# A transformer layer with a gated response: start-up loads reordered, one gather split over two DMA queues, the last batch's end in two halves

## The edit

In the start-up part SyncE's queue issues the mask of batch 1 earlier (behind x of batch 1 instead of behind the bias of batch 0), the two small q and k biases ahead of the weights wq and wk, the second bias tile of batch 1 (1 MB) behind the spills of batch 1, and wo and uvT behind the gather of batch 1. GpSimd converts the mask of batch 1 before body 0 instead of at its head. The Gram matrices (`gs_gram` on TensorE, `gs_begin` on VectorE) move from ahead of body 0 to a place inside it. For batch 1, SyncE gathers the stack rows of the even heads only, and ScalarE's queue gathers those of the odd heads, at two places of `body(0)`.

At the end, the last batch's down projection, transposes, reduction, response, sum and store are done for each half of 128 positions by itself, in PSUM banks of their own, with the end of batch 2 interleaved. For this batch the hidden state is no longer split in a high and a rest part for the reduction: it is multiplied in plain float32.

```diff
@@ -91,6 +91,9 @@
 def copied(heads, b, h):
 
     return len(heads) * b + sum(1 for k in heads if k <= h)
+
+
+STACK_PARTS = [((0, 2), (2, 1)), ((0, 1), (1, 2))]
...
@@ -204,6 +207,11 @@
         z_ps, t_ps = bank[6][:, S:2 * S], bank[5][:, 0:D]
         gs_ps = bank[6][0:2 * R, S:S + R]
 
+
+        last_hid = [tiles2(4)[:, 0], tiles2(0)[:, 0]]
+        last_hidT = [tiles2(7), tiles2(1)]
+        last_z = [bank[2][:, 0:P], bank[6][:, S:S + P]]
+        last_r = [tiles2(5)[:, 0], tiles2(4)[:, 0]]
...
@@ -313,8 +322,8 @@
                 sp.wait_ge(s_spill[t], 16 * 2 * b)
                 if b >= 3:
                     sp.wait_ge(s_qk, H // 2 * (b - 1))
-                for j in range(2):
-                    for at, parts in ((0, 2), (2, 1)) if t == 0 else ((0, 1), (1, 2)):
+                for j in range(1 if b == 1 else 2):
+                    for at, parts in STACK_PARTS[t]:
                         rows = slice(HD * (4 * j + at), HD * (4 * j + at + parts))
                         sp.dma_start(f32(stack[rows, b % 2, t]).rearrange("p m n -> p (m n)"), stack_rows(b, t, parts, j)).then_inc(s_stack[b % 2], 16)
...
@@ -322,6 +331,7 @@
             for qt in range(QT):
                 load_first_heads(qt)
             load_x01(sp, 1)
+            load_mask(1)
             for dst, src in loads_v:
                 sp.dma_start(dst, src).then_inc(s_load_v, 16)
             for qt in range(QT):
@@ -329,14 +339,11 @@
             for dst, src in loads_uv:
                 sp.dma_start(dst, src).then_inc(s_load_uv, 16)
             load_bias_tile(0, 1, 0)
-            for dst, src in ((wq[:], columns(Wq)), (wk[:], columns(Wk)), (bqk[:, 0], bq), (bqk[:, 1], bk)):
+            for dst, src in ((bqk[:, 0], bq), (bqk[:, 1], bk), (wq[:], columns(Wq)), (wk[:], columns(Wk))):
                 sp.dma_start(dst, src).then_inc(s_load_qk, 16)
             load_bias_tile(0, 1, 1)
-            load_mask(1)
-            for dst, src in loads_late:
-                sp.dma_start(dst, src).then_inc(s_load_late, 16)
             load_x(2)
-            load_bias(1, 0)
+            load_bias_tile(1, 0, 0)
 
             def body(b):
                 if b + 3 < B:
@@ -348,10 +355,16 @@
                 if b + 1 < B:
                     for t in range(2):
                         spill(b + 1, t)
+                    if b == 0:
+                        load_bias_tile(1, 0, 1)
                     for t in range(2):
                         gather(b + 1, t)
                 if b == 0:
+                    for dst, src in loads_late[:1]:
+                        sp.dma_start(dst, src).then_inc(s_load_late, 16)
                     load_bias(1, 1)
+                    for dst, src in loads_late[1:]:
+                        sp.dma_start(dst, src).then_inc(s_load_late, 16)
                 elif b < B - 1:
                     sp.wait_ge(s_tp, H * b)
                     load_bias(b + 1, 1)
@@ -374,9 +387,14 @@
...
             sp.wait_ge(s_pv, NG * B)
-            run_batches(1, B + 2, body2)
-            for par in range(2):
-                sp.wait_ge(s_out[par], 16 * B // 2)
+            run_batches(1, B + 1, body2)
+            last = B - 1
+            for t in range(QT):
+                sp.wait_ge(e_fin, t + 1)
+                sp.dma_start(out[last, t * P:(t + 1) * P], fin[:, last % 2, t]).then_inc(e_out, 16)
+            sp.wait_ge(s_out[0], 16 * B // 2)
+            sp.wait_ge(s_out[1], 16 * (B // 2 - 1))
+            sp.wait_ge(e_out, 16 * QT)
...
         @block.gpsimd
@@ -479,9 +497,10 @@
             mask_values(0)
             inv_std(1)
             normalise_x(1)
+            mask_values(1)
 
             def body(b):
-                if b + 1 < B:
+                if 1 <= b < B - 1:
                     mask_values(b + 1)
                 for place in GS_PLACES:
                     if place == "p" and b == B - 1:
@@ -765,6 +784,8 @@
                 if prep:
                     xT_out(b + 1)
                 reduce_head(b, 4)
+                if b == 0:
+                    gs_begin()
                 gs_rows(b, "a")
                 reduces(b, (5, 6))
                 if prep:
@@ -833,10 +854,10 @@
...
             reduces(first, (2,))
-            gs_begin()
             dve.wait_ge(s_sin, 2)
             nc.vector.tensor_scalar(modh[:], modt[:], 0.25, 0.25, ALU.mult, ALU.add)
             nc.vector.memset(pooled[:], 0.0)
+            nc.vector.memset(pooled_last[:], 0.0)
...
 
             def gate_hidden(b):
                 dve.wait_ge(s2_h1p, b + 1)
-                nc.vector.scalar_tensor_tensor(h1[:], bank[6][:, 0:GW], 1.0 / S, gb1[:], ALU.mult, ALU.add).then_inc(s2_h1, 1)
+                source = bank[3] if b == B - 1 else bank[6]
...
+
+            def last_hid_out(t):
+
+                dve.wait_ge(e_down, t + 1)
+                dve.wait_ge(s2_yb, B)
+                dve.wait_ge(s2_fin, B - 2)
+                nc.vector.tensor_tensor(hid[:, last % 2, t], last_hid[t], yb[:, last % 2, t], ALU.add).then_inc(e_hid, 1)
+
+            def last_z_rest(t):
+
+                dve.wait_ge(e_zh, t + 1)
+                cols = slice(t * P, (t + 1) * P)
+                nc.vector.tensor_tensor(zs[2 * R:4 * R, cols], last_z[t][2 * R:4 * R], f32(zs[2 * R:4 * R, cols]), ALU.subtract).then_inc(e_zl, 1)
+
+            def last_rsp_out(t):
+
+                dve.wait_ge(e_r, t + 1)
+                dve.wait_ge(s2_fin, B - 1)
+                nc.vector.tensor_tensor(rsp[:, t], last_r[t], cb[:], ALU.add).then_inc(e_rs, 1)
+
+            def last_fin_out(t):
+
+                dve.wait_ge(e_rs, t + 1)
+                dve.wait_ge(s2_str, B)
+                dve.wait_ge(s_out[last % 2], 16 * (B // 2 - 1))
+                nc.vector.scalar_tensor_tensor(fin[:, last % 2, t], rsp[:, t], strg[:, last % 2:(last % 2) + 1], hid[:, last % 2, t], ALU.mult, ALU.add).then_inc(e_fin, 1)
...
-            run_batches(1, B + 2, body2)
+            run_batches(1, B, body2)
+
+            hidT_rest(B - 2)
+            gT_rest(last, 3)
+            gate_hidden(B - 2)
+            gate_sum(B - 2)
+            last_hid_out(0)
+            z_rest(B - 2)
+            strength(B - 2)
+            rsp_out(B - 2)
+            last_z_rest(0)
+            fin_out(B - 2)
+            last_hid_out(1)
+            last_rsp_out(0)
+            gate_hidden(last)
+            gate_sum(last)
+            last_z_rest(1)
+            strength(last)
+            last_fin_out(0)
+            last_rsp_out(1)
+            last_fin_out(1)
...
@@ -1125,8 +1193,12 @@
                 copy_pT(b, 5)
                 exp_head(b, 8)
                 copy_pT(b, 6)
+                if b == 0:
+                    gather_odd(b + 1, 0)
                 pv_out(b, 0)
                 exp_head(b, 9)
+                if b == 0:
+                    gather_odd(b + 1, 1)
                 exp_head(b, 10)
                 copy_pT(b, 8)
                 exp_head(b, 11)
@@ -1149,6 +1221,13 @@
                 if b == B - 1:
                     hT_out(0)
                 copy_pT(b, 15)
+
+            def gather_odd(b, t):
+
+                act.wait_ge(s_spill[t], 16 * 2 * b)
+                for at, parts in STACK_PARTS[t]:
+                    rows = slice(HD * (4 + at), HD * (4 + at + parts))
+                    act.dma_start(f32(stack[rows, b % 2, t]).rearrange("p m n -> p (m n)"), stack_rows(b, t, parts, 1)).then_inc(s_stack[b % 2], 16)
 
...
-            run_batches(1, B + 2, body2)
+            run_batches(1, B, body2)
+
+            def last_hidT_out(t):
+
+                act.wait_ge(e_hidp, t + 1)
+                act.wait_ge(s2_hidl, B - 1)
+                for c in range(DC):
+                    ins = nc.scalar.activation(hidT[:, c, t * P:(t + 1) * P], last_hidT[t][:, c, 0:P], ACT.Copy, accum_out=pooled_last[:, t, c:c + 1])
+                ins.then_inc(e_hidT, 1)
+
+            def last_z_high(t):
+
+                act.wait_ge(e_zp, t + 1)
+                act.wait_ge(s2_r, B - 1)
+                nc.scalar.activation(zs[:, t * P:(t + 1) * P], last_z[t], ACT.Copy).then_inc(e_zh, 1)
+
+            gT_high(last, 3)
+            z_high(B - 2)
+            gate2(B - 2)
+            last_hidT_out(0)
+            last_z_high(0)
+            last_hidT_out(1)
+            last_z_high(1)
+            gate2(last)
 
...
@@ -1426,7 +1528,6 @@
             scores(first, 1)
             project_v(first)
             x_back(first)
-            gs_gram()
...
@@ -1445,6 +1546,7 @@
                 transposes(b, 0)
                 scores(b, 2)
                 if b == 0:
+                    gs_gram()
                     x_transpose(1)
                     pe.wait_ge(s_v, 1)
                 transposes(b, 1)
...
+            def last_down(t, fs):
+
+                if t == 0:
+                    pe.wait_ge(s2_hid, B - 1)
+                else:
+                    pe.wait_ge(s2_ua, u_done(True, last, 0))
+                for f in fs:
+                    if t == 0 and f % 2 == 0:
```

(68 more changed lines are left out.)

## What the kernel has to compute

```python
q, k, v = heads(x @ Wq + bq), heads(x @ Wk + bk), heads(x @ Wv + bv)   # x = LN(src)*(1+scale)+shift
scores = einsum("bhqd,bhkd->bhqk", q / sqrt(HEAD_DIM), k) + attention_bias
probs = softmax(where(src_mask, -inf, scores))
x = x + (merge(probs @ v) @ Wo + bo)
h = LN(x) * g2 + beta2
x = x + gelu2(h @ W1 + b1) @ W2 + b2            # gelu2(z) = z * sigmoid(1.702 z)

U_o, V_o = gram_schmidt(U), gram_schmidt(V)     # 32 columns, one after the other
basis = U_o @ V_o.T
pooled = x.mean(axis=1)
strength = sigmoid(relu(pooled @ gate_w1.T + gate_b1) @ gate_w2.T + gate_b2) * sigmoid(score)
feats = (x @ basis) @ basis.T[:, :32]
out = x + strength * (feats @ resp_w.T + resp_b + safety_bias)
```

## The kernel as it stood

| what | value |
|---|---|
| time, median of 3 runs | 243.34 us (243.25 to 247.06) |
| profiled execution | 242.88 us |
| span of its slowest core | 241.1 us (the cores: 230.6 to 241.1) |
| PE, TensorE matmul, busy | 207.9 us, 86% of the span |
| DVE, VectorE | 150.3 us, 62% |
| ACT, ScalarE | 138.4 us, 57% |
| POOL, GpSimd | 111.4 us, 46% |
| mean granted TensorE clock of the slowest core | 0.946 of full speed |
| DMA queue of SyncE | 31.64 MB, 48.8% of 16 engines' span |

### Profiler output for the unedited kernel

The page is one execution under the profiler, slowest core; times in us unless marked ns, Lnnn a source line. Parts: engine busy times, 40 slices in busy tenths (PEclk is TensorE's granted clock), DMA queues, the critical chain, the costliest instruction groups (busy, mean ns, idle before and its releaser), DMA issues.

```text
span 241.1 us, 4742 instructions; the slowest of 8 cores (230.6 to 241.1 us)
## 1 busy us (share of the span) xinstructions
PE 207.9 (86%) x1536; PEld 160.8 (67%) x1536; DVE 150.3 (62%) x520; ACT 138.4 (57%) x325; POOL 111.4 (46%) x308
## 2 busy tenths in 40 slices
PE   6989679798999989999899858879769899997961
PEld 6975457555675657667566435559669789996940
DVE  0547552556676854867566379956566675978353
ACT  2301353329987297874888826977956494656120
POOL 1132104777576783767444778787875200200000
PEclk9979999779999999999999998999997999999975
DMA  3876979998994999828999300000000000101011
GB/s 89 218 200 129 262 224 341 338 192 132 332 349 147 201 174 349 282 88 215 140 326 365 102 0 1 3 3 0 1 0 4 0 0 3 45 3 44 0 44 44
DMA packets 29560, 32.46 MB, mean 135 GB/s; under 512 B 5184, under 2 KB 26912, under 8 KB 28960
## 3 DMA queue, kind: packets, MB, share of 16 engines
q1 hardware_dynamic: 28832, 31.64, 48.8%
q10 hardware_dynamic: 704, 0.53, 0.8%
HBM read 27.97 MB, written 4.19 MB: 133 GB/s over the span
## 4 chain that ended last, share of the span: by engine, by line
PE 39%; POOL 19%; SPq 13%; DMA 8%; issue 8%; DVE 7%; ACT 4%; POOLq 0%; ACTq 0%; DVEq 0%
PE bank L1531 9%; PE bank L1518 6%; PE bank L1308 5%; POOL gab L407 4%; DMA stack<-qk_d 4%; DMA mk<-in_mask 4%; POOL gd L401 3%; PE bank L1335 3%; SPq L333 3%; PE bank L1279 2%; PE bank L1293 2%; PE bank L1363 2%; SPq L330 2%; SPq L326 2%; POOL gde L403 2%
## 5 line engine op out<-in xcount | busy, mean ns | idle before, releaser
L1010 ACT ACTIVATE ring<-ring,nmax 128x256 f32<-128x256 f32 x128 | 56.1, 502 | 21.6 <-DVE nmax L624 21.6
L624 DVE CUSTOM_DVE_ANT_0 ring<-bank,ring 128x256 f32<-128x256 f32 x128 | 46.3, 407 | 5.8 <-PE bank L1293 5.4
L1308 PE MATMUL bank<-ident,ring 128*128 128x128 f32 x256 | 41.7, 288 | 4.1 <-ACT pT L1015 3.4
L1308 PEld LDWEIGHTS bank<-ident,ring 128*128 128x128 f32 x256 | 28.6, 144 | 15.8 <-ACT pT L1015 7.9
L1015 ACT ACTIVATE pT<-bank 128x512 f32<-128x512 f32 x52 | 30.5, 591 | 9.6 <-PE bank L1308 9.6
L401 POOL TENSOR_TENSOR gd<-grow,expo 64x1 f32<-64x1 f32 x32 | 18.9, 590 | 20.9 <-DVE grow L541 20.5
L1518 PE MATMUL bank<-hT_parts,w_high 128*128 128x256 f32 x128 | 25.1, 295 | 1.6 <-DVE hT_parts L753 1.6
L1279 PE MATMUL bank<-maskb,identb 128*128 128x512 bf16 x64 | 19.2, 381 | 4.5 <-DVE nmax L624 4.4
L1518 PEld LDWEIGHTS bank<-hT_parts,w_high 128*128 128x128 f32 x128 | 20.5, 197 | 2.9 <-DVE hT_parts L753 2.0
L407 POOL TENSOR_TENSOR gab<-gde,expo 64x1 f32<-64x1 f32 x31 | 19.7, 634 | 2.6
L1531 PE MATMUL bank<-w_high,gT_high 128*128 128x256 f32 x64 | 18.9, 295 | 2.0 <-DVE gT_rest L864 2.0
(11 more groups left out here) (175 smaller groups left out, 445.7 us busy)
## 6 DMA issues: line engine op xcount, KB each, us to landing
ring<-in_fside SPq DMA_DIRECT2D x14, 1024.0 KB, 12.2
stack<-qk_d SPq DMA_DIRECT2D x12, 256.0 KB, 6.7
ring<-in_fside SPq DMA_DIRECT2D x4, 512.0 KB, 11.3
w<-in_W SPq DMA_DIRECT2D x2, 1024.0 KB, 13.8
qk_d<-qk_high SPq DMA_DIRECT2D x6, 256.0 KB, 2.8
qk_d<-qk_low SPq DMA_DIRECT2D x6, 256.0 KB, 2.1
stack<-qk_d SPq DMA_DIRECT2D x12, 128.0 KB, 6.6
xt<-in_x SPq DMA_DIRECT2D x4, 256.0 KB, 8.2
```

Of the source, the lines that this page charges most:

```text
L624: nc.vector.tensor_tensor_reduce(out=v, in0=score_ps[h % HG][:, qt], in1=v, scale=-1.0, scalar=ROW_MAX_NEG, op0=ALU.add, op1=ALU.min, accu ...
L1010: nc.scalar.activation(v, v, ACT.Exp, bias=nmax[:, b % 2, h, qt:qt + 1], scale=-1.0).then_inc(s_exp, 1)
L1308: ins = nc.tensor.transpose(tp_ps[h % 2][:, kt, qt * P:(qt + 1) * P], ring[:, slot, qt, h % CH, kt * P:(kt + 1) * P], ident[:])
```

## Expected

In body 0, neither TensorE nor bias loads alone set the pace; TensorE waits for q/k weights and biases, then batch 1's mask holds VectorE. Front 2.9 + end 1.9 = 4.8 us; 243.34 - 4.8 = 238.5 us, range 235.5 to 241.5.

## Measured

The edit cost 0.96% of the run time.

The changed kernel takes 245.94 us (median of 5 runs, 244.93 to 251.57), the kernel before 243.43 us beside it. The ratio is 1.0096, with a 95% interval of 1.005 to 1.0142: about 1% slower.

The account below looks back on a forecast made before the run.

Parts of the forecast that it names:

- The front of TensorE's work: Body 0, first q projection to batch 1's fill: 24.7 us nears 20.3; at most 5.4 us gained, 2.9 expected after stack wait.
- The stack of batch 1: Ahead of batch 1's scores: TensorE waits about 2.5 us; ScalarE's gather issues about 5 us ahead, takes 6.6 us to land.
- strongest way to the other side: Batch 1's stack or second bias tile lands some 8 us late: 246 us; slower by over 2% had chance 0.04.
- The later bodies: Bodies after body 0: linked through buffers and Gram-Schmidt steps, they should shift as a whole; no separate size given.
- The end: Last batch's down projection to store: dropped hidT split and halved steps, less added TensorE work, net gain about 1.9 us.
- the split that goes: Last batch's reduction: without the high and rest split of hidT, the chain loses 0.64 + 0.70 = 1.34 us.
- halved steps: Last batch's end: about five steps of 0.7 us are halved, gaining 1.75 us.
- work put between the downs: Last batch's end: TensorE does the first half's steps between parts of the second down projection, costing an estimated 1.2 us.

## Review

### Why the prediction was wrong

The forecast was 238.5 us; the kernel before took 243.43 us and the changed one 245.94 us, slower where a gain was forecast. The main cause is that the rows of batch 1's stack came later than TensorE could use them: from the issue of the first row to the landing of the last, the gather took 17.0 us in the mean of the cores instead of 12.4 us.

**The front of TensorE's work: right in its mechanism.** The prediction said that with the mask of batch 1 early and the Gram matrices out of the way, body 0 would come near the 20.3 us that body 1 takes from its first q projection to the next fill. On the slowest core of the changed kernel it took 52.98 - 31.77 = 21.2 us, where the slowest core of before took 24.7 us. Over the 8 cores the fill ahead of batch 1 comes 3.84 us earlier, of at most 5.4 us forecast. The traces bear the mask out: among the 16 cores of the kernel before and of the one with the halved end alone, the stretch took 20.9 to 22.4 us on the five whose mask was converted ahead of the first q projection, and 23.5 to 26.3 us on the other eleven. The Gram matrices stood ahead of body 0 on all of these, and no run moves them alone, so their move is not shown to give anything. What the prediction read as waiting was mostly slower work. These are body 1 of before on core 3, then body 0 of the changed kernel on core 1 (length, busy us of PE and the other engines, then granted clock, DMA share and GB/s):

```profile
69.97:90.26 20.29, 19.05 (x150) 13.01 (x149) 13.40 (x55) 13.85 (x32) 15.06 (x46) 1.00 0.84 192
```

```profile
31.77:52.98 21.21, 19.09 (x139) 12.70 (x137) 14.46 (x62) 13.37 (x31) 15.64 (x46) 1.00 0.85 216
```

In body 0 of before on core 3, TensorE was busy for 22.21 us at a granted clock of 0.86. Over the 8 cores, 1.74 us of the 2.96 us that the stretch lost were busy time of TensorE.

**The stack of batch 1: this step failed, and it is the main cause.** The prediction took TensorE's wait for these rows, which are spilled to DRAM and gathered back, as 2.5 us, from one gather's median landing of 6.6 us and some 5 us between ScalarE's issue of the last rows and the scores. The wait was 4.67 us in the mean of the cores. ScalarE issued its last row 6.8 us before TensorE was ready for it, but the row took 11.4 us to land, and it landed last on all 8 cores, 2.6 us behind SyncE's last. So the landing was mis-sized; already in the kernel before, the last row to land took 9.3 us. The spills did go out 3.04 us earlier, but the way from the last spill to the first product on the stack grew from 14.9 to 18.4 us, and the first product came at 58.65 us instead of 58.19 us. The front's gain was lost there to the last microsecond.

The reason is what the DMA engines carried ahead of the rows and beside them. From the first row's issue to the last landing their busy share was 0.95 in the kernel before and 0.99 in the changed one, in the mean of the cores, but 3.5 MB moved in that time instead of 2.1 MB, with the rows themselves 1.6 MB in both. The kernel before had shown full engines, 0.99 over body 0 of its slowest core, a row that the prediction did not look at.

The second bias tile, put behind the spills, and the rows of the odd heads, issued late by ScalarE beside wo and the next bias, each had a part in it. With the tile alone put back the wait was 3.60 us; with all rows on SyncE's queue alone 3.97 us; with both put back 2.76 us, the gather took 12.1 us with 2.0 MB moved, and the kernel took 0.9952 (0.9915 to 0.9988) of the time of the kernel before, where the whole change took 1.0096 (1.005 to 1.0142). So, by the ratios of two sets of runs, these two moves together turn a gain of half a per cent into a loss of one. What a megabyte of bias does not take from the rows, it takes from the spills: with both put back the last spill took 5.3 us to land instead of 2.9 us, and the first row went out 4.1 us behind that spill's issue instead of 1.4 us.

The prediction named a late stack as its strongest way to the other side, at 246 us for rows that land 8 us late. By its own terms that sum is 243.34 - 5.4 - 1.9 + 8 = 244.0 us, so it is luck that 246 us lies near the measured time: the rows were 4.67 us late, and the rest came from the clock and the later bodies.

**The clock behind the wait: not in the sum.** The prediction counted the wait as idle time only. When TensorE had stood for 4.19 us on the slowest core, its granted clock was 0.50, that is 1.2 GHz, and the stretch of body 1 took 31.04 us in the mean of the cores instead of 28.48 us. With 34 dummy transposes given to TensorE for the wait, the stack's first product came at the same time, and the stretch was back at 28.47 to 28.49 us on six of the 8 cores. That is a second cost of 2.56 us for a wait of 4.67 us. In the whole time it is not shown: with the dummy transposes the kernel took 1.0010 (0.9926 to 1.0094) of the kernel before. The Trainium skill ("TensorE: Matmul & The Clock Gate", What's actually happening) says that the array's clock is gated by how busy the engine has been; the trace agrees, 0.50 behind the wait on core 1 and 1.00 behind the dummy transposes on core 0.

**The later bodies: did not shift as a whole.** Waits for the stacks of batches 2 and 3 came up on three cores, 1.0 to 2.5 us each, and the start of batch 3 lost another microsecond in the mean. Why these came is open; a wait of 1.70 us of this kind also stood on one core of the kernel that had nothing of the change but the halved end.

**The end: right in its mechanism, mis-sized.** The prediction gave it 1.9 us: 1.34 us for the split that goes, 1.75 us for halved steps, less 1.2 us for work put between the downs. On core 0 the stretch from the gate product of batch 2 to the end of the span went from 18.02 to 16.89 us, a gain of 1.1 us; in the mean of the cores it was 0.75 us, as on three cores of the changed kernel the granted clock over the stretch was 0.89 and it took 18.4 us. The timelines of PE on core 0, first of before:

```profile
219.78 0.66 PE L1549 MATMUL bank<-gw,pooled 128*128 128x64 f32 x4 [1.74 <-ACT work L1084]
...
227.74 0.66 PE L1543 MATMUL bank<-ident,work 128*128 128x128 f32 x4 [0.55 <-DVE work L871]
229.33 0.66 PE L1549 MATMUL bank<-gw,pooled 128*128 128x64 f32 x4 [0.93 <-ACT work L1084]
230.90 0.35 PE L1561 MATMUL bank<-hidT_high,u_high 128*128 128x256 f32 x1 [0.91 <-DVE hidT_rest L897]
...
232.78 0.79 PE L1569 MATMUL bank<-t_parts,z_parts 128*128 128x256 f32 x2 [0.93 <-DVE z_parts L902]
```

and of the changed kernel:

```profile
221.01 0.66 PE L1705 MATMUL bank<-gw,pooled 128*128 128x64 f32 x4 [1.74 <-ACT work L1152]
...
230.05 0.44 PE L1661 MATMUL bank<-ident,work 128*128 128x128 f32 x2 [0.52 <-DVE work L953]
...
231.20 1.10 PE L1670 MATMUL bank<-gw,pooled_last 128*128 128x64 f32 x8 [0.59 <-ACT work L1304]
232.14 0.44 PE L1682 MATMUL bank<-work,u_high 128*128 128x128 f32 x2
```

The last transposes come 230.05 - 221.01 = 9.04 us behind the gate product instead of 227.74 - 219.78 = 7.96 us: 1.1 us of work put in between, close to the 1.2 us of the prediction. Behind them 237.9 - 230.05 = 7.85 us are left instead of 237.8 - 227.74 = 10.06 us, 2.2 us less, not 3.1 us. The prediction left out that the gate's product, now eight products instead of four, stands ahead of the reduction: 0.94 us from its start to the reduction's, where before it ran inside the wait for the rest of hidT. Part of the 2.2 us, by estimate 0.4 us, is the clock and not the halves: the granted clock was 0.70 over 229.33 to 237.80 us of before and 1.00 over 230.05 to 237.90 us of the changed kernel, and the two response products at 232.78 us took 0.79 us, where the two for batch 2 at 226.80 us had taken 0.40 us. With the halved end alone the whole time was 1.0000 (0.9958 to 1.0042) of the kernel before, so in the metric the gain is not shown.

### What to carry to other kernels

Before work is moved ahead, see which transfer ends last on its path and how busy the DMA engines are there: here, with a share of 0.95 to 0.99, TensorE came 3.84 us earlier only to wait longer, and the tile that was put off came back on the rows. Price a transfer that must go through DRAM by the whole way from its spill to its first use (14.9 us here), not by the landing of one piece (6.6 us). And count a wait of TensorE twice where the clock falls behind it: here 4.67 us of waiting cost a further 2.56 us.

### What the hardware showed that was not expected

The stack rows moved more slowly than bias at the same share of the 16 DMA engines. From 50 to 59 us of core 3 of the kernel before, the time of its gather, the engines moved 163 GB/s at a share of 1.06, and the bias behind it, from 61 to 64 us, 349 GB/s at 1.09. By these rates the 1.6 MB of rows take as long as some 3.4 MB of bias (an estimate). The low rate does not belong to rows alone: on core 1 of the changed kernel only the bias tile moved from 43 to 45 us, at 109 GB/s and a share of 0.72. Why is open.

The length of a wait alone did not decide what the clock did behind it. On one core of the kernel with nothing but the halved end, TensorE waited for 1.78 us and the next body took 28.49 us, as at the full clock; on one core of the kernel with the tile and the odd rows put back it waited for 1.80 us, and the next body took 30.04 us at a mean granted clock of 0.94.
